# TensorE gathers 4 of every 46 steps of a graph layer's neighbour rows by 0/1 matrices, GpSimd the other 42

## The diff under test

Rounds have 46 steps in 7 groups, and there are 34 of them. In rounds 1 to 32 POOL issues 42 gathers, and the rows of the last 4 steps come from PE: for each of the 49 blocks of 128 nodes a 0/1 matrix `oh` (128 nodes by 4 x 128 edges) is made, 3 of 7 by DVE in one instruction and 4 of 7 by ACT in two, and PE multiplies it with the block's rows, which lie in SBUF in a high and a low part (`zh`, `zl`), so 392 matmuls of 256 columns a round. The sums are built one round ahead, and ACT copies them into the ring (`result`). `oh` has 7 slots. `ids` holds the round's 512 source numbers in every partition, read by a DMA. The target counts are made in 7 blocks of 7 columns a round. The product with `wg` moves behind round 31: its left side is read back, already split, from DRAM (`zs`), in 14 halves of 448 columns. For this the first stage also stores its transposed rows (`zT_d`), and DVE, ACT and SP split them a sixteenth a round, as they split the experts' weights before. DVE's `drain` between two steps of the maximum is replaced by a wait on the semaphore `s_ch`. All loops are written out. Left out of the diff are the SBUF places, the semaphores reused, the splitting itself and the unchanged bodies that only moved.

```diff
-GRP = 6
-NG = 9
-STEPS = GRP * NG
-ROUNDS = 29
+NG = 7
+GS = (7, 7, 7, 7, 6, 6, 6)
+GO = tuple(sum(GS[:g]) for g in range(NG + 1))
+STEPS = GO[NG]
+ROUNDS = 34
 WIN = ROUNDS * STEPS
+NPE = 4
+PSLOT = STEPS - NPE
+PG = ROUNDS - 2
+SLOTS = 7
+BD = (1, 3, 5)
+BA = (0, 2, 4, 6)
...
                 def store(c, last):
+                    wait(sp, s_zc, 2 * c + 2)
+                    sp.dma_start(zT_d[:, :, bass.ds(c * CW, CW)], zc[:]).then_inc(s_zts, 16)
...
+        def rounds(body):
+
+            for i in range(PG):
+                body(i, i % 2, (i % (2 * NE) // 2, i < 2 * NE))
...
+        def by_pool(i, g):
+
+            return GS[g] - (NPE if g == NG - 1 and 1 <= i <= PG else 0)
...
                     for g in range(NG):
                         if i:
                             pool.wait_ge(s_st[g], 16 * i)
-                            pool.wait_ge(s_scan, NG * i + g + 2 - NG)
-                        for k in range(g * GRP, (g + 1) * GRP):
+                            pool.wait_ge(s_ch, STEPS * (i if g == NG - 1 else i - 1) + GO[g + 1] % STEPS + 1)
+                        for k in range(GO[g], GO[g] + by_pool(i, g)):
                             pool.indirect_dma_start(ring[:, k, :], None, ztab,
                                                     bass.IndirectOffsetOnAxis(ap=src_i[:, STEPS * i + k:STEPS * i + k + 1], axis=0)
                                                     ).then_inc(s_g[g], 16)
 
             @block.scalar
             def _(act):
-                act.sem_inc(s_hh, 1)
+                def result(i, h):
+                    act.wait_ge(s_st[NG - 1], 16 * i)
+                    act.wait_ge(s_ch, STEPS * i + 1)
+                    wait(act, s_acc0, i)
+                    act.activation(ring[:, PSLOT:STEPS, :].rearrange("p s n -> p (s n)"),
+                                   ps[:, bass.ds(2 * h + 2, 2), :].rearrange("p b n -> p (b n)"), ACT.Copy).then_inc(s_pe, 1)
+
+                def distance(i, h, g, v):
+                    wait(act, s_ohf, NT * i + SLOTS * g + v + 1)
+                    act.activation(oh[:, v, :], ids[:, bass.ds(h, 1), :].rearrange("p a n -> p (a n)"), ACT.Abs,
+                                   bias=nodeneg[:, bass.ds(SLOTS * g + v, 1)]).then_inc(s_ab, 1)
+
+                def one_hot(i, g, j, v):
+                    wait(act, s_ab, NA * i + len(BA) * g + j + 1)
+                    act.activation(oh[:, v, :], oh[:, v, :].bitcast(F32), ACT.Relu, bias=ones[:, 0:1], scale=-1.0).then_inc(s_oha, 1)
+
...
+                def hots(i, h, g):
+                    distance(i, h, g, BA[0])
+                    for j in range(1, len(BA)):
+                        distance(i, h, g, BA[j])
+                        one_hot(i, g, j - 1, BA[j - 1])
+                    one_hot(i, g, len(BA) - 1, BA[-1])
+
+                def numbers(i, h):
+                    wait(act, s_ids, 16 * i + 16)
+                    act.activation(ps[:, bass.ds(6 + h, 1), :].rearrange("p a n -> p (a n)"),
+                                   ids[:, bass.ds(h, 1), :].rearrange("p a n -> p (a n)"), ACT.Copy).then_inc(s_idp, 1)
+
+                def body(i, h, piece):
+                    hots(i, h, 0)
+                    if not (isinstance(i, int) and i == 0):
+                        result(i, h)
+                    if not (isinstance(i, int) and i == PG - 1):
+                        if not (isinstance(i, int) and i == 0):
+                            wait(act, s_ohd, ND * i)
+                        numbers(i + 1, 1 - h)
+                    if piece is not None:
+                        high(i, piece[1])
+                    for g in range(1, NG):
+                        hots(i, h, g)
+
                 bn_sqrt(act, KC, s_bnv, s_bsd, 1)
+                act.wait_ge(s_srcT, 1)
+                act.activation(srcTs[:], ps[:, 6, 0:P], ACT.Copy).then_inc(s_srcS, 1)
+                for c in range(NCH):
+                    act.wait_ge(s_zr[c], 16)
+                    act.activation(zh[:, c * TPC:(c + 1) * TPC, :], zl[:, c * TPC:(c + 1) * TPC, :].bitcast(F32), ACT.Copy).then_inc(s_zh, 1)
                 act.wait_ge(s_bnd, 1)
+                numbers(0, 0)
+                rounds(body)
...
+                for c in range(NCH):
+                    sp.dma_start(zl[:, c * TPC:(c + 1) * TPC, :].bitcast(F32), rows(ztab, c, False)).then_inc(s_zr[c], 16)
+                sp.wait_ge(s_srcS, 1)
+                sp.dma_start(srcT_d.rearrange("g (s w) -> (g s) w", w=P), srcTs[:]).then_inc(s_srcD, 16)
+                sp.wait_ge(s_srcD, 16)
...
+                def columns(i, h):
+                    sp.dma_start(ids[:, bass.ds(h, 1), :].rearrange("p a n -> p (a n)"),
+                                 srcT_d[bass.ds(i, 1), :].rearrange("a n -> (a n)").partition_broadcast(P)).then_inc(s_ids, 16)
+
+                def store(i, g):
+                    wait(sp, s_ch, STEPS * i + GO[g + 1])
+                    sp.dma_start(run_rows(STEPS * i + GO[g], GS[g]),
+                                 ring[:, GO[g]:GO[g + 1], :].rearrange("p s n -> p (s n)")).then_inc(s_st[g], 16)
+
...
+                def body(i, h, piece):
+                    first = isinstance(i, int) and i == 0
+                    if not (isinstance(i, int) and i == PG - 1):
+                        wait(sp, s_ids, 16 * i + 16)
+                        if not first:
+                            wait(sp, s_oha, NA * i)
+                        columns(i + 1, 1 - h)
+                    if piece is not None:
+                        fetch(i, piece[0], h, piece[1])
+                    for g in range(NG):
+                        store(i, g)
+                        if g == 4 and piece is not None:
+                            keep(i, piece[0], h, piece[1])
...
+                for j in range(3):
+                    half(j)
+                for g in range(NG):
+                    store(PG, g)
+                    half(3 + g)
+                for g in range(NG):
+                    store(PG + 1, g)
+                    if 3 + NG + g < NHALF:
+                        half(3 + NG + g)
...
+                def chain(i, k):
+                    if k in GO:
+                        dve.wait_ge(s_g[GO.index(k)], gathered(i, GO.index(k)))
+                    if k == PSLOT and 1 <= i <= PG:
+                        dve.wait_ge(s_pe, i)
+                    if STEPS * i + k:
+                        dve.wait_ge(s_ch, STEPS * i + k)
+                    before = k - 1 if k else (0 if i == 0 else STEPS - 1)
+                    dve.scalar_tensor_tensor(out=ring[:, k, :], in0=ring[:, before, :],
+                                             scalar=pen[:, STEPS * i + k:STEPS * i + k + 1], in1=ring[:, k, :],
+                                             op0=ALU.add, op1=ALU.max).then_inc(s_ch, 1)
+
+                def one_hot(i, h, g, v):
+                    wait(dve, s_ohf, NT * i + SLOTS * g + v + 1)
+                    dve.tensor_scalar(oh[:, v, :], ps[:, bass.ds(6 + h, 1), :].rearrange("p a n -> p (a n)"),
+                                      nodef[:, SLOTS * g + v:SLOTS * g + v + 1], None, ALU.is_equal).then_inc(s_ohd, 1)
...
+                def body(i, h, piece):
+                    first = isinstance(i, int) and i == 0
+                    wait(dve, s_idp, i + 1)
                     for g in range(NG):
-                        scan_group(i, g)
-                        one_hots(i, g)
-
+                        k = GO[g]
+                        if first:
+                            row_low(g)
+                        chain(i, k)
+                        one_hot(i, h, g, BD[0])
+                        chain(i, k + 1)
+                        one_hot(i, h, g, BD[1])
+                        chain(i, k + 2)
+                        one_hot(i, h, g, BD[2])
+                        chain(i, k + 3)
+                        if piece is not None:
+                            low_hots(i, g)
+                        chain(i, k + 4)
+                        if piece is not None:
+                            high_hots(i, g)
+                        for k in range(GO[g] + 5, GO[g + 1]):
+                            chain(i, k)
+                        if g == 3 and piece is not None:
+                            low(i, piece[1])
...
+                def picked(i, par, counted, first):
+
+                    two = (4, 2)[par]
+                    if not first:
+                        wait(pe, s_pe, i - 1)
...
+                    for g in range(0, NG):
+                        if isinstance(i, int) and i == 0:
+                            wait(pe, s_zl, g + 1)
+                        if counted:
+                            counts(NG * i + g)
+                        for v in range(SLOTS):
+                            if v in BD:
+                                wait(pe, s_ohd, ND * i + len(BD) * g + BD.index(v) + 1)
+                            else:
+                                wait(pe, s_oha, NA * i + len(BA) * g + BA.index(v) + 1)
```

(189 more changed lines are left out.)

319 lines of the change are left out of this document (123 added, 196 removed).

## The computation

```python
def batch_norm(x, gamma, beta):
    mu = jnp.mean(x, axis=0)
    var = jnp.mean((x - mu) ** 2, axis=0)
    return (x - mu) * jax.lax.rsqrt(var + EPS) * gamma + beta
h = batch_norm(x @ w1.T + b1, g1, bt1)
diff = h[src] - h[dst]
m = jax.ops.segment_max(diff, dst, num_segments=N)
m = jnp.where(jnp.isfinite(m), m, 0.0)
hg = jnp.concatenate([h, m], axis=-1)
hg = jax.nn.gelu(batch_norm(hg @ wg.T + bg, gg, btg))
out = batch_norm(hg @ w2.T + b2, g2, bt2) + res
```

## The kernel as it stood

| | |
|---|---|
| median of three runs | 3304.4 us |
| the profiled execution | 3301.12 us, span 3299.4 us |
| PE busy | 1354.4 us (41%), 8629 matmuls |
| DVE busy | 1871.3 us (57%) |
| ACT busy | 713.6 us (22%) |
| POOL busy | 1649.1 us (50%) |
| DMA | 574.95 MB, mean 174 GB/s |

### Profiler output for the unedited kernel

The page is one execution under the profiler, slowest core; times in us unless marked ns, Lnnn a source line. Parts: engine busy times, 40 slices in busy tenths (PEclk is TensorE's granted clock), DMA queues, the critical chain, the costliest instruction groups (busy, mean ns, idle before and its releaser), DMA issues. The chain is left out here.

```text
span 3299.4 us, 26481 instructions
## 1 busy us (share of the span) xinstructions
PE 1354.4 (41%) x8629; PEld 1198.7 (36%) x8629; DVE 1871.3 (57%) x3453; ACT 713.6 (22%) x770; POOL 1649.1 (50%) x1660
## 2 busy tenths in 40 slices
PE   5200000000001111112111120067799999999998
PEld 5200000000000111112111110056689989989998
DVE  7555655555555555555555554357655555555544
ACT  3100000000000000000000000013465555656554
POOL 3477777777777777777777777742100000000000
PEclk9655555555555555555555555578899999999999
DMA  7856666666656666666666666520223233232231
GB/s 231 298 200 222 231 226 223 220 222 219 207 197 212 208 207 213 216 205 212 211 204 215 209 208 207 201 90 21 91 77 118 96 121 130 101 118 107 97 107 69
DMA packets 173214, 574.95 MB, mean 174 GB/s; under 512 B 32800, under 2 KB 76790, under 8 KB 165908
## 3 DMA queue, kind: packets, MB, share of 16 engines
q1 hardware_dynamic: 95076, 359.62, 29.3%
q0 software_dynamic: 78000, 213.65, 21.7%
HBM read 329.52 MB, written 243.62 MB: 174 GB/s over the span
## 5 line engine op out<-in xcount | busy, mean ns | idle before, releaser
L617 POOL DMA_INDIRECT ring<-ztab,src_i x1566 | 1550.2, 990 | 501.2 <-issue 474.1
L704 DVE SCALAR_TENSOR_TENSOR ring<-ring,pen 128x256 f32<-128x256 f32 x1566 | 762.2, 487 | 868.8 <-DMA ring<-ztab,src_i 765.3
L822 PE MATMUL ps<-oh_hi,oh_lo 128*128 128x49 bf16 x1566 | 107.9, 217 | 1651.5 <-DVE oh_hi L717 1651.5
L822 PEld LDWEIGHTS ps<-oh_hi,oh_lo 128*128 128x128 bf16 x1566 | 75.4, 116 | 1689.7 <-DVE oh_hi L717 1687.8
L1280 ACT ACTIVATE av<-ps,vecs 128x896 f32<-128x896 f32 x224 | 246.3, 1099 | 348.6 <-PE ps L182 348.5
L715 DVE TENSOR_TENSOR oh_lo<-lo,ps 128x768 bf16<-128x768 bf16 (+1 forms) x243 | 246.2, 1013 | 23.2 <-issue 0.9
L1392 DVE TENSOR_TENSOR h2l<-av,h2h 128x896 fp32r<-128x896 f32 x112 | 122.3, 1093 | 213.1 <-ACT h2h L1282 213.1
L1399 DVE SCALAR_TENSOR_TENSOR y<-ps,wv,y 128x256 f32<-128x256 f32 x392 | 168.8, 478 | 111.1 <-PE ps L1573 110.5
L1571 PE MATMUL ps<-fw,h2h 128*128 128x256 f32 x784 | 225.2, 287 | 3.3 <-DVE h2l L1392 3.3
L1572 PE MATMUL ps<-fw,h2l 128*128 128x256 f32 x784 | 222.4, 284 | 0.0
L1573 PE MATMUL ps<-fw,h2h 128*128 128x256 f32 x784 | 222.2, 283 | 0.0
(11 more groups left out here) (234 smaller groups left out, 2543.1 us busy)
## 6 DMA issues: line engine op xcount, KB each, us to landing
runs<-ring SPq DMA_DIRECT2D x261, 768.0 KB, 3.6
fw<-wsp SPq DMA_DIRECT2D x56, 1536.0 KB, 6.6
ring<-ztab,src_i POOLq DMA_INDIRECT x1566, 3.0
res_d<-x_all SPq DMA_DIRECT2D x7, 896.0 KB, 7.9
ztab<-tabc SPq DMA_DIRECT2D x7, 896.0 KB, 5.9
y<-res_d SPq DMA_DIRECT2D x7, 896.0 KB, 7.1
xr<-in_Wx SPq DMA_DIRECT2D x1, 6144.0 KB, 24.9
wsp<-xh SPq DMA_DIRECT2D x8, 768.0 KB
```

The costliest lines, as they stand in the source:

```text
L617: pool.indirect_dma_start(ring[:, k, :], None, ztab, bass.IndirectOffsetOnAxis(ap=src_i[:, STEPS * i + k:STEPS * i + k + 1], axis=0)).then ...
L704: r = dve.scalar_tensor_tensor(out=ring[:, k, :], in0=ring[:, before, :], scalar=pen[:, bass.ds(STEPS * i + k, 1)], in1=ring[:, k, :], op0 ...
L822: r = pe.matmul(ps[:, 0, 0:NT], oh_lo[:, j, :], oh_hi[:, j, :], start=False, stop=False)
```

## On the chip

Run time went down by 3.2%.

The changed kernel takes 3197.2 us (median of 4 runs, 3195.85 to 3200.54) beside 3303.7 us before (median of 4 runs, 3302.63 to 3304.59): ratio 0.9679, 95% interval 0.9662 to 0.9696, a gain of 106.5 us. In a second series of runs, that of the experiments, the same kernel took 3184.3 us beside 3299.6, ratio 0.9656 (0.9639 to 0.9674); the experiments are compared with that run. The 13 us between the two series are larger than the spread within either, so a gain or a loss is taken within one series. The spans of the two profiled executions, 3299.4 and 3194.1 us, differ by 105.3 us.

A forecast was written before the change was run, and what follows sets the result against it. The prediction took POOL's issuing of gathers to bound the gather stage: 168 us gained, less 67 for coupled engines and 20 for additions at start and end, a gain of about 80 us, so 3223 us, range 3155 to 3345.

The forecast's parts named there:

- POOL's issuing bounds the gather stage, before and after: Gather stage: POOL issues 1436 gathers instead of 1566, one each 1.295 us, a gain of 168 us if nothing else sets the pace.
- Four engines within a tenth of each other: Gather rounds: POOL, PE, DVE and ACT, with only 7 matrix slots between them, make rounds 56 to 57 us, losing some 67 us.
- The clock stays up under steady work: PE in the gather rounds: steady work holds full clock, 51 us a round; at half clock a round takes over 80 us.
- About 10 us at the start: Before the gathers and DVE's start: reading 6.4 MB of rows back and the first stage's added stores cost about 10 us.
- About 10 us at the end: After the last gather: the product with wg, 336 matmuls behind round 31, ends some 10 us later.
- The strongest way to slower: Gather rounds: coupled waits drop PE's clock in part of each, a round takes 61 us, kernel near 3367 us; slower 0.27.

## Looking back

### Why the prediction was right, and where it missed

The forecast was 3223 us, a gain of about 80; the gain was 106.5 us (3303.7 to 3197.2). The main cause of the gain is that POOL, whose issuing of gathers sets the pace, issues 130 fewer of them, 1.295 us each. The direction and this reason were right; one term of the sum, 67 us for engines that hold each other up, failed, two were too small and one was missing, and as these errors have opposite signs they cancelled in part. The experiments told below ran in a second series, where the changed kernel took 3184.3 us and the one before 3299.6.

- **POOL's issuing bounds the gather stage, before and after: right, and the main cause of the result.** The forecast took 130 gathers off POOL at 1.295 us each, 168 us. With all the matrix work kept and POOL gathering all 46 steps again, the kernel took 3348.6 us (one run) against 3184.3 us in the same series, 164 us more, and 128 gathers lengthened the stage by 165.8 us, 1.295 us each.
- **Four engines within a tenth of each other, so a round of 56 to 57 us and 67 us lost: this step failed.** By the forecast's own numbers only three were close, POOL at 54.4 us a round, PE at 51 and DVE at 49, while ACT was put at 40. PE's and ACT's work was right: PE was busy 1400.2 of 1500 us of steady work, 51.3 us of a 55.0 us round, and ACT 38.6 us. DVE had 43.9, as it was busy 1197.1 of those 1500 us; the forecast added up durations, while the trace shows the next instruction starting before the last has ended (1009.02 us, 0.48 us long, the next at 1009.43). What was wrong is that their nearness would cost time. A steady round took 55.0 us, 54.5 in the second series, against the 54.4 that 42 gathers take at 1.295 us each. With no matrix made or multiplied at all the kernel took 3171.8 us against 3184.3, 12.5 us less, and a round 54.3 us. In the trace PE, DVE and ACT wait for each other in a chain whose last link waits for POOL; POOL itself looks only at ring slots freed nearly a round earlier, and never waited for DVE longer than the 0.3 us that lie between any two gathers.
- **The clock stays up under steady work: right.** The granted clock was 0.98 in the steady stretch, its upper level (2.4 GHz), with PE busy 93% of it; without the matrices it was 0.50 (1.2 GHz), with PE busy 9%.
- **About 10 us at the start, for reading the rows back and for the added stores: somewhat too small.** The first gather started 13.3 us later. With the added stores of transposed rows and the waits for them taken out it started at 115.9 us instead of 130.2 and the kernel took 3168.7 us, 15.6 less, so they cost all of it. Reading the rows back cost POOL no wait: DVE began only at 167 us, but POOL had 46 free slots, 60 us of gathers, to go on with from 129.8 us.
- **About 10 us at the end, for the product behind round 31: the smaller part of its cost.** The forecast had it end some 10 us after the last gather, and it ended 13 us after, at 2048 us; the stretch behind the last gather grew by 2.9 us. It cost more through SP, which the forecast had not seen: a store that POOL needs stood behind a read that waits for the product, and POOL waited 18.3 us. Without the product the kernel took 3164.1 us, 20.3 less; the wait was gone, and 5.5 of the 20.3 us lay behind the last gather.
- **Not foreseen: the gather instruction itself grew**, from a mean of 990 ns to 1010, worth 29 us (1000 ns in the second series). Splitting the rows into high and low parts on VectorE with two inputs in SBUF holds it up: with the second input taken from PSUM the kernel took 3172.5 us, 11.9 less, and the mean was 991 ns. Gathers are held beside the two-input instructions of the running maximum too, before the change as well, and how the rest of the 29 us divides wasn't separated. The Trainium skill, page "SBUF — State Buffer", section "Who interferes with whom", says that a VectorE instruction with two SBUF inputs contends with a GpSimd instruction that reads SBUF. The trace agrees: a gather, 0.96 us long when undisturbed, took 2.69 us beside a 2.02 us instruction with two SBUF inputs.

So the sum that the traces give in the first series is -168.3 for the gathers, +28.7 for their longer instruction, +18.0 for the one wait, +13.3 at the start and +2.9 at the end: -105.4, against spans that differ by 105.3. The forecast lost 67 us to coupling, where nearly none was lost, had 20 us for the start and the product, where 34 were, and nothing for the longer gather, where 29 were. That the total came within 27 us of the forecast is in part luck: 67 us too much lost on one term stood against 43 too little on the others. The strongest way to slower, that PE's clock falls in part of each round, did not come: the granted clock was 0.98.

### What to carry to other kernels

When work moves off the bounding engine onto three others that come close to its pace, ask what the bounding engine itself waits for; if it looks only at buffers that come free nearly a round earlier, the others can be busy 70 to 93% of the time, as here, and cost it next to nothing, and the gain is the count of instructions removed times the spacing in the trace. Look for what the change adds at the ends: a transfer queued behind one that waits for later work, and stores added to the stage before the first gather, took back 34 of 168 us here. And look at what runs beside the instruction that sets the pace: VectorE instructions with two SBUF inputs made its gathers longer.

### What the runs showed of the hardware that was not expected

- A gather that POOL starts within a VectorE instruction with two SBUF inputs ends, in nearly every case, no sooner than 0.82 to 0.84 us after that instruction's end; undisturbed it ends 0.96 us after its own start. It took 2.69 us when it started 0.17 us into an instruction of 2.02 us, 1.60 us when 0.18 us into one of 0.95 us, and 1.15 us when 0.16 us into one of 0.48 us. With the second input in PSUM and the same 2.02 us, none of 13 was held. In the first trace of the changed kernel, 181 of 187 gathers that started 0.08 to 0.35 us into the 0.48 us instruction of the running maximum were held, and none of 198 that started within the 1.08 us instruction on `oh_lo`, whose second input is in PSUM.
- The same kernel's mean gather was 1010 ns in one series and 1000 ns in another (median 960 and 957), which is most of the 13 us between its two medians, 3197.2 and 3184.3 us; the kernel before differed by 4 us (3303.7 and 3299.6). What makes the two series differ isn't shown.
